# Softmax attention of a four-layer kernel: the probabilities' transposes written into the block-diagonal buffer by the Vector engine, four 32-partition blocks a pair, in place of one transpose and four SyncE transfers

## The chip, the cores and the metric

The kernel runs on one core of one Trainium2 chip. The metric is the time of one execution on the device in microseconds (us): the median of three runs. Engines are named as in the profile: PE (TensorE, with its weight loads PEld), DVE (VectorE), ACT (ScalarE), POOL (GpSimd), and the DMA queue of SyncE (SPq).

## What is computed

Four layers run one after the other over x, 16 sequences of 256 tokens of 128 features, float32: a linear attention (A), a softmax attention with a mixture of experts (M), another linear attention (B), and M again with the same weights.

```python
x = x + _L0_attn_a_ref(_layernorm(x), ...)
x = x + _L0_ffn_ref(_layernorm(x), ...)      # M, first time
x = x + _L0_attn_b_ref(_layernorm(x), ...)
x = x + _L0_ffn_ref(_layernorm(x), ...)      # M, second time
```

The change lies in the attention of M. It attends over the first axis of its input, 16 positions, in 4 heads of 32:

```python
scores = jnp.einsum('bhqd,bhkd->bhqk', q, k) * (1.0 / np.sqrt(hd))
att = jax.nn.softmax(scores, axis=-1)
o = jnp.einsum('bhqk,bhkd->bhqd', att, v)
...
y = _layer_norm(x + _mha(x, Wqkv, bqkv, Wo, bo), g1, be1)
z = _layer_norm(y + _moe(y, Wg, W1, b1, W2, b2), g2, be2)
```

## The kernel before

The 4096 tokens are 32 tiles of 128, worked on as 16 pairs. Each engine has its own program, written out by hand, and the programs meet in semaphores. `attention_block(n, ...)` (n = 0 and 1, its two uses) does the attention part of M, the gate of the experts and the sorting of the tokens by expert; `table` and `experts` follow it.

In `attention_block` every engine runs through numbered bodies (`pipeline`). `has(k)` says that the body works on pair i - k, so an engine's body holds pieces of up to a dozen pairs, in the order in which the code is written. A pair passes through these steps:

- DVE takes the statistics of the tile (`bn`, L517, L1154), POOL makes the shift and scale (L1201 to L1206), ACT normalises (L1033), PE turns the tile (L900), ACT copies it.
- PE makes q, v and k (L890, L892, L946). ACT copies them, and DVE spreads half of k over its heads (L1116, "kd"). PE makes the scores of all heads (L937, waits for kd).
- DVE takes the maximum (L1085), subtracts it (L1103), ACT takes the exponential, DVE sums and inverts (L1141, L1167, L1070) and multiplies (L1089) into `p_x`, 128 partitions by 256.
- DVE transposes `p_x` in blocks of 32 by 32 into `p_c` (L1109). SyncE then copies each group of 32 partitions of `p_c` into its own quarter of `p_t`, the block-diagonal buffer, which is zero elsewhere (L872 to L877). PE multiplies with v (L963), ACT copies, PE multiplies with Wo (L924, L925), ACT copies into `tmp` (L1027).
- DVE takes the statistics of `tmp` (L517, L1098, "agg1"), POOL makes shift and scale, ACT writes the rows to be sorted (L1016), POOL adds x to them (L1213).
- PE and DVE find the expert and the place of each token (L906 to L915; L1065, L1076, L1122 to L1148, L1159), and POOL scatters the two tiles to DRAM (L1220). After the last scatter and a table on DVE, `experts` starts.

Bodies do not run in step: the DVE body that transposes pair p is p + 8, and in that same body stand the maximum of pair p + 1, kd of pair p + 2 and agg1 of pair p - 3. `p_x`, `p_c` and `p_t` have three slots each. In code, what the steps touch:

```python
dve.wait_ge(g["prob"], o + p + 1)
after(dve, p_in[c], uses(p, 3, 64) - 64)
nc.vector.transpose(p_c[:, c, :], p_x[:, c, :, :, :].rearrange("p g a k -> p (g a k)")).then_inc(g["p_c"], 1)
```

Of the kernel before, what the change touches and what calls it, by code (L numbers as in the profile page):

```python
# [29 lines left out]
P = 128  # L30
# [4 lines left out]
PAIRS = NT // 2  # L35
HA = 16
HM, DM = 4, 32
# [18 lines left out]
def pipeline(eng, n, depth, unroll, body, first):  # L56

    assert first >= depth - 1 and (n - first) % unroll == 0

    def peeled(i):
        body(i, i, lambda k: 0 <= i - k < n, lambda k, slots=unroll: (i - k) // slots)
    for i in range(first):
        peeled(i)
    if n > first:
        with eng.Fori(0, (n - first) // unroll) as j:
            for u in range(first, first + unroll):
                body(j * unroll + u, u, lambda k: True,  # L70
                     lambda k, slots=unroll: j * (unroll // slots) + (u - k) // slots)
    for i in range(n, n + depth - 1):
        peeled(i)


def after(eng, sem, count):

    if not (isinstance(count, int) and count <= 0):
        eng.wait_ge(sem, count)


def build(nc, A, out):

    ctx = ExitStack()
    with ctx:
# [3 lines left out]
        def sem(name):  # L89
            return ctx.enter_context(nc.semaphore(name))  # L90
# [79 lines left out]
        p_x = sb("p_x", [P, 3, 2 * HM, 2, 16])  # L170
# [30 lines left out]
        late = sb("late", [P, 6144])  # L201
# [4 lines left out]
        def parts(whole, *shapes):  # L206

            at, cut = 0, []
            for shape in shapes:
                size = int(np.prod(shape))  # L210
                part = whole[:, at:at + size]
                names = "abcdef"[:len(shape)]
                if len(shape) > 1:
                    part = part.rearrange(f"p ({' '.join(names)}) -> p {' '.join(names)}",
                                          **dict(zip(names[1:], shape[1:])))
                cut.append(part)
                at += size
            assert at <= whole.shape[1], at
            return cut
# [14 lines left out]
        hid, = parts(hid_f, (2, FC, 2 * P))  # L234

        k_x, p_t = parts(early, (3, HM, 2 * P), (3, 4, 2 * HM, 32))
        _, q_x, p_c, s16, v_m = parts(late, (2 * P,), (3, 2, 2 * P), (3, 2 * P), (3, 2 * HM, 16), (6, 2, P))
        zt_m, zg_t = zt[:, :, :, :].rearrange("p c n t -> p (c n) t"), z0[:, :, :, :].rearrange("p c n t -> p c (n t)")

        we_t, passed, rows_m, rows_c, ends_m = parts(late, (3, EW), (ET, 1 + E), (ET, E), (ET, E), (E, E))  # L240
# [88 lines left out]
        a = {n[10:]: A[n] for n in A if n.startswith("L0_attn_a_")}  # L329
        f = {n[7:]: A[n] for n in A if n.startswith("L0_ffn_")}  # L330
# [48 lines left out]
        k_cleared, p_cleared = sem("k_cleared"), sem("p_cleared")  # L379
# [30 lines left out]
        def hat(width, lhsT, rhs, bias, dst, **kw):  # L410
# [20 lines left out]
                   for e in (0, 4)]  # L431
# [4 lines left out]
                        parts=[(n * P, P, [(wb_raw[:, m, (c + n) * P:(c + n + 1) * P], centre[:, :])])  # L436
                               for n in range(4)]) for m in range(3) for c in (0, 4)]
# [5 lines left out]
        for h0 in (0, 1, 8, 9):  # L443
            lo = DB * (h0 % 2)
            hats_b.append(dict(width=4 * P, dst=vo[:, h0:h0 + 7:2, :], scale=DB ** -0.5,
                               parts=[(n * P, P, [(wb_t[lo:lo + DB, 2, h0 // 2 + n, :], wb_o[lo:lo + DB, h0 // 2 + n, :])])
                                      for n in range(4)]))
# [370 lines left out]
        def hats_between(n, i):  # L818
# [8 lines left out]
            "stats0", "stats1", "agg0", "agg1", "step", "rstd", "shift", "z0", "z1", "turned0", "turned1", "zt0", "zt1",  # L827
            "qv", "kk", "q", "k", "kd", "v", "s", "max", "centred", "exp", "sum", "prob", "p_c", "att", "att_t", "wo",
            "wo_kept", "gate", "gate_read", "best", "seen", "gone0", "hot", "rank", "placed", "pos", "pay_x")}
        p_in = [sem(f"m_p_in{k}") for k in range(3)]  # L830
        sorted_ = [sem(f"m_sorted{k}") for k in range(PAYS)]
        wb_in = sem("wb_in")
        totals, cleared = sem("m_totals"), sem("m_cleared")
# [14 lines left out]
        def attention_block(n, src_dram, stored_before):  # L848


            o, ob = n * PAIRS, n * M_BODIES
# [3 lines left out]
            def uses(pair, slots, each):  # L855

                return each * (n * len(range(pair % slots, PAIRS, slots)) + pair // slots + 1)

            @on("sync")
            def _(sp):  # L860
                g = m_s
                for sem_, count in stored_before:
                    sp.wait_ge(sem_, count)
                rows = src_dram[:, :].rearrange("(t p) d -> p t d", p=P)
                for k, (lo, hi) in enumerate(G_PARTS):
                    sp.dma_start(xa[:, lo:hi, :], rows[:, lo:hi, :]).then_inc(x_back[k], 16)

                def body(i, s, has, lap):
                    c = i % 3
                    if i == 0:  # L870
                        sp.wait_ge(p_cleared, 2 * n + 2)
                    sp.wait_ge(g["p_c"], o + i + 1)  # L872
                    after(sp, g["att"], o + i - 2)
                    for q in range(4):
                        rows_q = slice(32 * q, 32 * q + 32)
                        sp.dma_start(p_t[rows_q, c, q, :, :], p_c[rows_q, c, :].rearrange("p (g k) -> p g k", k=32))\
                            .then_inc(p_in[c], 16)  # L877
                pipeline(sp, PAIRS, 1, 1, body, PAIRS)

            @on("tensor")  # L880
            def _(pe):
                g = m_s

                def body(i, s, has, lap):
                    if has(1):
                        p = i - 1
# [4 lines left out]
                        for t in range(2):  # L891
                            last = nc.tensor.matmul(QV[:, 256 + t * P:256 + (t + 1) * P], zt_m[:, p % 6, t * P:(t + 1) * P],  # L892
                                                    wf_qkv[:, 2 * D:], start=True, stop=True)
                        last.then_inc(g["qv"], 1)
                    if has(0):
# [3 lines left out]
                        for t in range(2):  # L899
                            last = nc.tensor.transpose(TT[:, t * P:(t + 1) * P], z1[:, i % 3, t, :], ident[:, :])  # L900
                        last.then_inc(g["turned0"], 1)
                    if has(8):
                        p, c = i - 8, (i - 8) % 3
# [6 lines left out]
                    if has(7):  # L910
                        p = i - 7
                        pe.wait_ge(g["zt1"], o + p + 1)
                        after(pe, g["gate_read"], o + p)
                        for t in range(2):
                            last = nc.tensor.matmul(GB[:, t * E:(t + 1) * E], zg_t[:, p % 3, t * P:(t + 1) * P], wg[:, :],  # L915
                                                    start=True, stop=True)
                        last.then_inc(g["gate"], 1)
                    if has(5):
                        p = i - 5
                        pe.wait_ge(g["att_t"], o + p + 1)  # L920
                        after(pe, g["wo_kept"], o + p)
                        for t in range(2):
                            cut = slice(t * P, (t + 1) * P)
                            nc.tensor.matmul(WO[:, cut], att_t[:, p % 3, cut], wf_o[:, :], start=True, stop=False)  # L924
                            last = nc.tensor.matmul(WO[:, cut], zt_m[:, p % 6, cut], rf0[:, :], start=False, stop=True)  # L925
                        last.then_inc(g["wo"], 1)
                    if has(1):
                        p, c = i - 1, (i - 1) % 3
# [4 lines left out]
                        for t in range(2):  # L933
                            for two in range(2):
                                for q in range(4):
                                    at = t * P + 32 * q
                                    last = nc.tensor.matmul(SB[32 * q:32 * q + 32, t * 64:(t + 1) * 64],  # L937
                                                            q_x[:, c, two, at:at + 32],
                                                            k_x[:, c, :, at + 16 * two:at + 16 * two + 16],
                                                            start=(two == 0), stop=(two == 1))  # L940
# [7 lines left out]
                    if has(6):  # L948
                        p = i - 6
# [3 lines left out]
                        for t in range(2):  # L953
                            last = nc.tensor.transpose(TT[:, 256 + t * P:256 + (t + 1) * P], pay[:, p % PAYS, t, 0:D], ident[:, :])
                        last.then_inc(g["turned1"], 1)
                    if has(4):
                        p, c = i - 4, (i - 4) % 3
                        pe.wait_ge(p_in[c], uses(p, 3, 64))
                        pe.wait_ge(g["v"], o + p + 1)
                        after(pe, g["att_t"], o + p)  # L960
                        for t in range(2):
                            for h in range(HM):
                                last = nc.tensor.matmul(AV[DM * h:DM * (h + 1), t * P:(t + 1) * P],  # L963
                                                        v_m[:, p % 6, t, DM * h:DM * (h + 1)], p_t[:, c, :, t * HM + h, :],
                                                        start=True, stop=True)
                        last.then_inc(g["att"], 1)
# [88 lines left out]
            def _(dve):  # L1055
                g = m_s

                def body(i, s, has, lap):
# [3 lines left out]
                    if has(13):  # L1062
                        p = i - 13
# [3 lines left out]
                    if has(8):  # L1067
                        c = (i - 8) % 3
# [4 lines left out]
                    if has(13):  # L1073
                        p, c = i - 13, (i - 13) % 3
# [3 lines left out]
                    if has(11):  # L1078
                        p = i - 11
                        dve.wait_ge(g["wo_kept"], o + p + 1)  # L1080
                        bn([tmp[:, p % 3, 0, :], tmp[:, p % 3, 1, :]], p % 3, 2, g["stats1"])
                    if has(7):
                        p = i - 7
                        dve.wait_ge(g["s"], o + p + 1)
                        nc.vector.tensor_reduce(out=mx[:, p % 3, :], in_=scores, axis=AX.X, op=ALU.max).then_inc(g["max"], 1)  # L1085
                    if has(8):
                        p, c = i - 8, (i - 8) % 3
# [5 lines left out]
                    if has(11):  # L1093
                        p, c = i - 11, (i - 11) % 3
                        dve.wait_ge(g["stats1"], o + p + 1)
                        after(dve, g["step"], ob + p + 7)
                        for k in (2, 3):
                            last = nc.vector.bn_aggr(mvs[:, c, k, :], stats[:, c, k, :])  # L1098
                        last.then_inc(g["agg1"], 1)
                    if has(7):  # L1100
                        p, c = i - 7, (i - 7) % 3
# [2 lines left out]
                                                ALU.subtract).then_inc(g["centred"], 1)  # L1104
                    if has(8):
                        p, c = i - 8, (i - 8) % 3
                        dve.wait_ge(g["prob"], o + p + 1)
                        after(dve, p_in[c], uses(p, 3, 64) - 64)
                        nc.vector.transpose(p_c[:, c, :], p_x[:, c, :, :, :].rearrange("p g a k -> p (g a k)")).then_inc(g["p_c"], 1)  # L1109
                    if has(6):  # L1110
                        p, c = i - 6, (i - 6) % 3
                        if p == 0:
# [6 lines left out]
                    if has(13):  # L1119
                        p = i - 13  # L1120
# [3 lines left out]
                    if has(12):  # L1124
                        p = i - 12
                        after(dve, g["hot"], o + p)
                        nc.vector.tensor_tensor(gone[:, p % 3, 0, :], gone[:, (p - 1) % 3, 1, :], hot[:, (p - 1) % 3, 1, :], ALU.add)
                    if has(13):
                        p = i - 13
# [8 lines left out]
                    if has(7):  # L1138
                        p, c = i - 7, (i - 7) % 3
                        dve.wait_ge(g["exp"], o + p + 1)  # L1140
                        nc.vector.tensor_reduce(out=sums[:, c, :], in_=s16[:, c, :, :], axis=AX.X, op=ALU.add).then_inc(g["sum"], 1)  # L1141
                    if has(12):
                        p = i - 12
# [5 lines left out]
                    if has(1):  # L1149
                        p, c = i - 1, (i - 1) % 3  # L1150
# [5 lines left out]
                    if has(12):  # L1156
                        p = i - 12
# [501 lines left out]
```

## Time and profile before

| | |
|---|---|
| median of three runs | 749.51 us (746.27, 751.47, 749.51) |
| the profiled execution: its time / its span | 745.96 us / 744.0 us |
| busy share of the span: PE, DVE, ACT, POOL | 87%, 68%, 44%, 58% |
| mean granted PE clock | 0.932 of full |
| attention block, first use: first transpose of `p_x` to end of the last scatter | 196.2 to 293.0 us |
| attention block, second use | 537.8 to 631.6 us |

The profile is of one execution. Busy time is the time in which an engine's instruction was at work; an instruction that another engine holds up while it runs is busy too. In a row, "idle before <-" names what ended the idle time just ahead of an instruction. Consecutive instructions of one engine can overlap by a little, so what an instruction takes from its engine is read from start to start.

### The profile page before, as it was taken

The numbers are of one execution on the slowest core, as the hardware profiler recorded it, in microseconds if no ns is written. First come the engines' busy times: TensorE is split into PE (matmuls) and PEld (weight loads), VectorE is DVE, ScalarE is ACT, GpSimd is POOL, SyncE is SP. The second block draws the span as 40 slices with busy tenths as digits, with TensorE's granted clock in tenths as the row PEclk, the third lists the DMA queues.
The fourth block names the chain that finished last, engine by engine and source line by source line (L and its number), as shares of the span: only waits on it lengthen the run. The fifth ranks groups of instructions, "written<-read, shape, count | busy, mean of one in ns | idle before, by whom it ended". The sixth has DMA issues, their size and how long they took to land.

```text
span 744.0 us, 19831 instructions
## 1 busy us (share of the span) xinstructions
PE 647.9 (87%) x5918; PEld 557.8 (75%) x5918; DVE 508.8 (68%) x1987; ACT 324.2 (44%) x861; POOL 434.3 (58%) x951
## 2 busy tenths in 40 slices
PE   4899999986899983899997999998599995699993
PEld 2688888873588863799996777887378874598993
DVE  2578888856889866588884344433789875587884
ACT  2232223311688841455542222221498942355551
POOL 5555555663458885277775433341448887076776
PEclk9899999998999985799999999999799986799997
DMA  7940000004012241333224000000412221222220
GB/s 192 347 159 22 16 14 14 15 22 128 16 31 86 83 164 58 81 85 84 80 57 131 8 23 19 18 21 22 122 38 75 85 81 70 67 87 77 80 71 21
DMA packets 58745, 53.35 MB, mean 72 GB/s; under 512 B 7632, under 2 KB 53628, under 8 KB 58480
## 3 DMA queue, kind: packets, MB, share of 16 engines
q1 hardware_dynamic: 51338, 36.65, 18.1%
q0 software_dynamic: 5568, 12.97, 4.9%
q10 hardware_dynamic: 1766, 2.83, 1.1%
q8 instruction: 37, 0.61, 0.4%
q14 instruction: 36, 0.29, 0.1%
HBM read 31.07 MB, written 19.83 MB: 68 GB/s over the span
## 4 chain that ended last, share of the span: by engine, by line
PE 43%; DVE 23%; POOL 13%; issue 10%; DMA 3%; DVEq 3%; ACT 2%; ACTq 1%; POOLq 1%; SPq 0%
PE wide L1515 4%; PE bank L1501 4%; PE wide L1488 4%; DVE early L753 3%; POOL sorted_dram L1220 3%; DVE hid_f L1405 3%; PE bank L1353 3%; PE bank L946 3%; DVEq L1398 2%; PE bank L937 2%; PE wide L462 2%; PE bank L890 2%; POOL rstd L540 2%; DVE z L544 2%; DVE stats L1401 2%
## 5 line engine op out<-in xcount | busy, mean ns | idle before, releaser
L1353 PE MATMUL bank<-zt,late 128*128 128x128 f32 x624 | 93.1, 291 | 3.3 <-DVE hid_f L1405 1.4
L1310 POOL TENSOR_TENSOR rstd<-var_e,half_neg 128x1 f32<-128x1 f32 x78 | 55.3, 709 | 69.3 <-DVE var_e L1415 65.6
L1353 PEld LDWEIGHTS bank<-zt,late 128*128 128x128 f32 x624 | 79.6, 197 | 11.9 <-issue 4.5
L1220 POOL DMA_INDIRECT sorted_dram<-rows_e,pos x64 | 65.6, 1025 | 21.0 <-issue 15.3
L526 POOL TENSOR_TENSOR both_m<-stats 128x2 f32<-128x2 f32 (+1 forms) x54 | 10.7, 199 | 101.1 <-DVE stats L517 101.1
L1386 ACT ACTIVATE late<-we 128x512 f32 x78 | 49.3, 632 | 30.7 <-PE bank L1353 24.6
L1364 PE MATMUL wide<-late,hid_f 128*128 128x128 f32 x416 | 55.2, 276 | 0.8 <-DVE tmp L1411 0.8
L1364 PEld LDWEIGHTS wide<-late,hid_f 128*128 128x128 f32 x416 | 50.6, 192 | 1.3 <-issue 1.1
L1405 DVE TENSOR_SCALAR hid_f<-bank 128x256 f32<-128x256 f32 x78 | 33.1, 425 | 21.3 <-PE bank L1353 15.3
L540 POOL TENSOR_TENSOR rstd<-spread_m,half_neg 128x2 f32<-128x2 f32 (+1 forms) x54 | 44.9, 832 | 4.2
L1201 POOL TENSOR_TENSOR var_m<-mvs,eps 128x2 f32<-128x2 f32 (+1 forms) x50 | 10.1, 203 | 63.1 <-DVE mvs L1154 31.6
L1314 POOL DMA_INDIRECT out<-xout,dest x39 | 40.8, 1045 | 6.4 <-DVE xout L1422 4.9
L1378 ACT ACTIVATE zt<-bank 128x128 f32<-128x128 f32 x78 | 21.5, 276 | 51.5 <-PE bank L1343 51.1
L1535 ACT ACTIVATE late<-wide 128x1024 f32<-128x1024 f32 x16 | 16.4, 1024 | 61.3 <-PE wide L1488 61.3
L1314 POOL DMA_INDIRECT x_dram<-xout,dest x39 | 40.1, 1027 | 3.6 <-DVE xout L1422 2.6
L1204 POOL TENSOR_TENSOR rstd<-var_m,half_neg 128x2 f32<-128x2 f32 (+1 forms) x50 | 39.9, 798 | 3.9
L1381 ACT ACTIVATE hid_f<-bank 128x256 f32<-128x256 f32 x78 | 29.9, 383 | 25.1 <-PE bank L1353 23.2
L1033 ACT ACTIVATE z<-xa,shift,rstd 128x128 f32<-128x128 f32 x64 | 28.0, 490 | 27.0 <-POOL shift L1206 27.0
L1016 ACT ACTIVATE rows_e<-tmp,shift,rstd 128x128 f32<-128x128 f32 x64 | 28.2, 487 | 26.0 <-POOL shift L1206 25.8
L1427 DVE COPY late<-we 128x640 f32 x78 | 38.0, 487 | 2.0 <-issue 1.1
L1343 PE MATMUL bank<-ident,rows_e 128*128 128x128 f32 x78 | 22.4, 287 | 18.3 <-DMA rows_e<-sorted_dram 18.3
L1565 DVE COPY late<-wide 128x1024 f32<-128x1024 f32 x16 | 19.6, 1225 | 26.0 <-PE wide L1515 26.0
(267 smaller groups left out, 1932.7 us busy)
## 6 DMA issues: line engine op xcount, KB each, us to landing
rows_e<-sorted_dram SPq DMA_DIRECT2D x78, 128.5 KB
xa<-x_dram SPq DMA_DIRECT2D x9, 640.0 KB, 6.3
we<-L_ffn_W SPq DMA_DIRECT2D x16, 256.0 KB
x_dram<-xout SPq DMA_DIRECT2D x32, 128.0 KB, 1.8
early<-late SPq DMA_DIRECT2D x128, 32.0 KB
sorted_dram<-L_attn_a_x ACTq DMA_DIRECT2D x2, 1028.0 KB
rows_e<-L_ffn_b SPq DMA_DIRECT2D x1, 2048.0 KB
sorted_dram<-rows_e,pos POOLq DMA_INDIRECT x64, 2.7
```

Source lines behind the costliest of these rows:

```text
L540: nc.gpsimd.tensor_tensor(rstd[:, slot, w], spread_m[:, slot, 0, w], half_neg[:, w], ALU.pow).then_inc(rstd_made, 1)
L1204: nc.gpsimd.tensor_tensor(rstd[:, c, w], var_m[:, c, w], half_neg[:, w], ALU.pow).then_inc(g["rstd"], 1)
L1220: nc.gpsimd.indirect_dma_start(sorted_dram[n][:, :], bass.IndirectOffsetOnAxis(ap=pos[:, p % 3, t:t + 1], axis=0), pay[:, p % PAYS, t, :], ...
L1310: nc.gpsimd.tensor_tensor(rstd[:, s % 3, 0:1], var_e[:, s % 3, :], half_neg[:, 0:1], ALU.pow).then_inc(g["rstd"], 1)
L1314: nc.gpsimd.indirect_dma_start(target, bass.IndirectOffsetOnAxis(ap=dest[:, c, :], axis=0), xout[:, c, 0, :], None, bounds_check=T - 1, oo ...
L1353: last = nc.tensor.matmul(to[:, (m % 2) * P:(m % 2 + 1) * P], we_t[:, c1, m * P:(m + 1) * P], zt[:, c1, 0, 0:P], start=True, stop=True)
L1364: nc.tensor.matmul(VB[c2][:, 0:P], hid_e[:, c2, m, :], we_t[:, c2, F + m * P:F + (m + 1) * P], start=(m == 0), stop=False)
L1381: nc.scalar.activation(hid_e[:, c1, 0:2, :], HA_[:, 0:256].rearrange("p (m t) -> p m t", m=2), ACT.Relu).then_inc(g["relu_a"], 1)
L1386: nc.scalar.activation(we_t[:, c, 0:F], we[:, bass.ds(e, 1), 0:F].rearrange("p a n -> p (a n)"), ACT.Copy).then_inc(g["w1"], 1)
L1405: nc.vector.tensor_scalar_max(hid_e[:, c1, 2:4, :], HB_[:, 0:256].rearrange("p (m t) -> p m t", m=2), 0.0).then_inc(g["relu_b"], 1)
L1427: nc.vector.tensor_copy(we_t[:, c, F:], we[:, bass.ds(e, 1), F:].rearrange("p a n -> p (a n)"))\
L1488: last = nc.tensor.matmul(XW[:, 512 * k:512 * (k + 1)], gram[:, c2, :], wk[:, 512 * k:512 * (k + 1)], start=True, stop=True)
```

## The change

DVE no longer writes `p_c`. It transposes each group of 32 partitions of `p_x` by itself, straight into that group's quarter of `p_t`: four instructions of 32 partitions by 256 instead of one of 128 by 256. The buffer `p_c`, the three semaphores `p_in` and SyncE's whole loop (4 transfers of 32 KB a pair, 64 in each use of the block) are gone. DVE takes over SyncE's waits: on the cleared buffer, once, and on the product of the pair three before, which read the slot. PE waits for DVE's semaphore `p_c`, which now says that `p_t` is written.

```diff
-        _, q_x, p_c, s16, v_m = parts(late, (2 * P,), (3, 2, 2 * P), (3, 2 * P), (3, 2 * HM, 16), (6, 2, P))
+        _, q_x, s16, v_m = parts(late, (2 * P,), (3, 2, 2 * P), (3, 2 * HM, 16), (6, 2, P))
-        p_in = [sem(f"m_p_in{k}") for k in range(3)]
-                def body(i, s, has, lap):
-                    c = i % 3
-                    if i == 0:
-                        sp.wait_ge(p_cleared, 2 * n + 2)
-                    sp.wait_ge(g["p_c"], o + i + 1)
-                    after(sp, g["att"], o + i - 2)
-                    for q in range(4):
-                        rows_q = slice(32 * q, 32 * q + 32)
-                        sp.dma_start(p_t[rows_q, c, q, :, :], p_c[rows_q, c, :].rearrange("p (g k) -> p g k", k=32))\
-                            .then_inc(p_in[c], 16)
-                pipeline(sp, PAIRS, 1, 1, body, PAIRS)
...
-                        pe.wait_ge(p_in[c], uses(p, 3, 64))
+                        pe.wait_ge(g["p_c"], o + p + 1)
...
+                        if p == 0:
+                            dve.wait_ge(p_cleared, 2 * (n + 1))
                         dve.wait_ge(g["prob"], o + p + 1)
-                        after(dve, p_in[c], uses(p, 3, 64) - 64)
-                        nc.vector.transpose(p_c[:, c, :], p_x[:, c, :, :, :].rearrange("p g a k -> p (g a k)")).then_inc(g["p_c"], 1)
+                        after(dve, g["att"], o + p - 2)
+                        for q in range(4):
+                            rows_q = slice(32 * q, 32 * q + 32)
+                            last = nc.vector.transpose(p_t[rows_q, c, q, :, :].rearrange("p g k -> p (g k)"),
+                                                       p_x[rows_q, c, :, :, :].rearrange("p g a k -> p (g a k)"))
+                        last.then_inc(g["p_c"], 1)
```

On DVE, in one of the full bodies of the attention block, the program of before reads as follows (line, operation, written and read buffers, size, and in brackets the semaphores it waits for):

```order
L1103 TENSOR_TENSOR late<-bank,mx 128x128 [waits m_max]
L1109 STREAM_TRANSPOSE late<-p_x 128x256 [waits m_p_in1,m_prob]
L1116 TENSOR_TENSOR early<-bank,k_mask 64x512 [waits m_s,m_kk]
L1122 TENSOR_TENSOR place<-wide,hot 128x16 [waits m_rank]
L1127 TENSOR_TENSOR gone<-gone,hot 128x8 [waits m_hot]
```

The same place on DVE in the changed kernel (`late` holds `p_c` before, `early` holds `p_t`; line numbers shift):

```order
L1091 TENSOR_TENSOR late<-bank,mx 128x128 [waits m_max]
L1101 STREAM_TRANSPOSE early<-p_x 32x256 [waits m_att,m_prob]
L1101 STREAM_TRANSPOSE early<-p_x 32x256 x3
L1110 TENSOR_TENSOR early<-bank,k_mask 64x512 [waits m_s,m_kk]
L1116 TENSOR_TENSOR place<-wide,hot 128x16 [waits m_rank]
L1121 TENSOR_TENSOR gone<-gone,hot 128x8 [waits m_hot]
```

Three more transposes stand between the subtraction of the maximum and kd, for which PE's scores wait.

On SyncE, at the start of the first use of the block, the queue of before goes from the loads of the tiles into the copies:

```order
L866 DMA xa<-x_dram 128x10x128 x3
L876 DMA early<-late 32x256 [waits m_p_c,p_cleared]
L876 DMA early<-late 32x256 x3
L876 DMA early<-late 32x256 [waits m_p_c]
L876 DMA early<-late 32x256 x3
```

In the changed kernel SyncE goes from the same loads to the weights of layer B:

```order
L865 DMA xa<-x_dram 128x10x128 x3
L1581 DMA early<-L_attn_b_Wq 128x1024 [waits m_s]
L1581 DMA early<-L_attn_b_Wk 128x1024
L1581 DMA early<-L_attn_b_Wv 128x1024
```

These loads stood behind the copies of the last pair and now wait only for the last scores.

## Rows read from the trace of the kernel before

**Rows 1.** Windows: stretch (us), its length, busy time (instructions), PE clock, DMA share, GB/s.

```profile
core 0: us, PE busy (x) PEld busy (x) DVE busy (x) ACT busy (x) POOL busy (x), PEclk, DMA share, GB/s
221.70:267.80 46.10, 44.88 (x688) 38.06 (x676) 40.29 (x220) 37.84 (x120) 39.16 (x64) 1.00 0.27 81
267.80:293.10 25.30, 16.83 (x112) 14.35 (x111) 12.65 (x77) 7.07 (x18) 19.95 (x32) 0.63 0.40 136
```

**Rows 2.** Waits: of PE from 205 to 267 us; of SyncE's queue from 190.

```profile
PEld wide L963 <- issue: 2.5, 13, 0.3
...
SPq L876 <- DVE late L1109: 28.4, 15, 2.4
```

**Rows 3.** Timeline of DVE, part of one body: start (us), duration, line, operation.

```profile
238.68 0.43 DVE L1109 STREAM_TRANSPOSE late<-p_x 128x256 f32<-128x256 f32 x1
239.14 0.69 DVE L1116 TENSOR_TENSOR early<-bank,k_mask 64x512 f32<-64x512 f32 x1
240.43 0.17 DVE L1122 TENSOR_TENSOR place<-wide,hot 128x16 f32<-128x16 f32 x1 [0.60 <-PE wide L908]
...
243.12 0.42 DVE L1089 TENSOR_TENSOR p_x<-late,inv 128x256 f32<-128x256 f32 x1
243.46 0.24 DVE L1098 BATCH_NORM_AGGREGATE mvs<-stats 128x2 f32<-128x6 f32 x2
...
243.79 0.43 DVE L1109 STREAM_TRANSPOSE late<-p_x 128x256 f32<-128x256 f32 x1
```

**Rows 4.** Timeline of DVE, late in the first use, where no kd follows the transpose.

```profile
263.66 0.44 DVE L1109 STREAM_TRANSPOSE late<-p_x 128x256 f32<-128x256 f32 x1
264.06 0.17 DVE L1122 TENSOR_TENSOR place<-wide,hot 128x16 f32<-128x16 f32 x1
```

**Rows 5.** Lines of DVE and one instruction's rows: durations in ns against partitions.

```profile
L1116 DVE TENSOR_TENSOR early<-bank,k_mask x32: 694/694/695, 187.5 to 597.9; 64x512 f32<-64x512 f32 x32
...
L481 DVE SCALAR_TENSOR_TENSOR we<-rows_e,wide x8: 686/688/689, 174.5 to 199.1; 128x512 f32<-128x512 f32 x8
```

**Rows 6.** Timeline of DVE: first and sixteenth transpose of each use.

```profile
196.23 0.43 DVE L1109 STREAM_TRANSPOSE late<-p_x 128x256 f32<-128x256 f32 x1
...
267.80 0.41 DVE L1109 STREAM_TRANSPOSE late<-p_x 128x256 f32<-128x256 f32 x1
...
537.75 0.43 DVE L1109 STREAM_TRANSPOSE late<-p_x 128x256 f32<-128x256 f32 x1
...
606.42 0.41 DVE L1109 STREAM_TRANSPOSE late<-p_x 128x256 f32<-128x256 f32 x1
```

**Rows 7.** Waits of DVE, 196.2 to 267.7 us, then 537.7 to 606.3.

```profile
DVE place L1122 <- PE wide L908: 3.7, 7, 0.8
DVE stats L517 <- ACT tmp L1027: 2.2, 3, 0.9
...
DVE place L1122 <- PE wide L908: 3.9, 7, 0.8
DVE stats L517 <- ACT tmp L1027: 2.9, 3, 1.3
```

**Rows 8.** L1148 grouped over both stretches and singly, with the POOL instruction beside it.

```profile
L1148 DVE TENSOR_TENSOR seen<-seen,rank_w 128x16 f32<-128x16 f32 x11 | 4.1, 369 | 0.4
...
L1148 DVE TENSOR_TENSOR seen<-seen,rank_w x32: 174/252/721, 216.2 to 626.3; 128x16 f32<-128x16 f32 x32
...
226.05 0.73 POOL L1213 TENSOR_TENSOR rows_e<-xa,b2f 128x256 f32<-128x256 f32 x1
...
226.10 0.71 DVE L1148 TENSOR_TENSOR seen<-seen,rank_w 128x16 f32<-128x16 f32 x1
```

**Rows 9.** Timeline of DVE and POOL: the hand-over to the tail, and the last scatter.

```profile
267.64 0.24 DVE L1098 BATCH_NORM_AGGREGATE mvs<-stats 128x2 f32<-128x6 f32 x2
...
268.88 0.20 POOL L1201 TENSOR_TENSOR var_m<-mvs,eps 128x2 f32<-128x2 f32 x1
...
292.07 0.97 POOL L1220 DMA_INDIRECT sorted_dram<-rows_e,pos  x1 [0.30 <-issue]
```

**Rows 10.** Windows: PE less busy, at the full clock and at a lower one.

```profile
536.00:544.00 8.00, 6.60 (x135) 5.12 (x135) 7.52 (x35) 7.66 (x26) 2.83 (x11) 1.00 0.13 31
272.00:280.00 8.00, 8.00 (x66) 6.74 (x66) 3.80 (x22) 3.27 (x9) 6.86 (x14) 0.62 0.70 261
```

## The prediction

> **What bounds the kernel now.** I read the windows first, stage by stage, and only the two uses of the attention block can change. In the middle of the first one three engines are nearly full at once: in 46.1 us PE is busy 44.9, DVE 40.3 and POOL 39.2 [rows 1]. After the last transpose only POOL's scatters go on steadily [rows 1]. Then the waits. Of the copies that the change removes, PE shows nothing: ahead of the product that reads `p_t` it idles 2.5 us over 13 bodies, 0.3 at most, and that is issue time, no transfer [rows 2]. SyncE does wait for DVE, 28.4 us in all [rows 2], and nobody waits for SyncE. So the transfers are hidden; removing them gives nothing on the path. What the change adds is work on DVE, and DVE has little room. From transpose to transpose a full body takes 243.79 - 238.68 = 5.11 us, of which DVE waits 0.60, for PE [rows 3]. Without that wait its body would be 4.5.
>
> **The change part by part.**
>
> *The four transposes.* The duration of one at 128 by 256 is 0.43 us, and kd starts 0.46 behind its start [rows 3]. The trace has none of 32 partitions. For the price by size I take an instruction of the same free size whatever its partitions: 64 by 512 takes 694 ns and 128 by 512 takes 688 [rows 5]. So each new transpose costs what the old one did, and three are added a pair. What each takes from DVE is a spacing, and for that there are three rows. An ordinary instruction of 256 elements gives way after 0.34 (L1089 to L1098) [rows 3]; a transpose followed by an instruction on all partitions after 0.40 [rows 4]; a transpose followed by kd, which lies on partitions 64 and up, after 0.46 [rows 3]. The new ones each begin on other partitions than the one before, as kd does, so I take 0.46 and keep 0.34 as the lower bound. The Trainium skill (VectorE: DVE Perf Modes, section "Two Vector instructions with no wait between them") says the same as a rule: an instruction whose operands start in another group of 32 partitions than the last ones waits until all earlier Vector instructions have finished. By that rule the spacing is the whole duration and the sum stands as below; by the overlap of the 0.40 row it would be 5.4 us less in all. The trace agrees, 0.46 against 0.40.
>
> Between the first and the sixteenth transpose of a use, 196.23 to 267.80 and 537.75 to 606.42 [rows 6], lie 15 bodies. Each gets 3 more spacings: 45 x 0.46 = 20.7 us more DVE work in each use. What the sixteenth itself adds falls into the tail, on an engine that is half idle there [rows 1], and I count it at nothing; uncovered it would be 1.4.
>
> *What absorbs it.* DVE's own waits. In the first stretch they are 3.7 + 2.2 = 5.9 us, in the second 3.9 + 2.9 = 6.8 [rows 7]. They are waits for PE's rank product and for ACT's `tmp`, each released within the body. With a DVE body of 4.5 + 1.4 = 5.9 against PE's 5.11, PE and ACT run ahead and I take these waits as gone.
>
> *A stall that moves.* L1148, 16 elements a partition, takes 174 ns at best and 369 on average in the first stretch [rows 8]. The long ones stand beside POOL's L1213: L1148 begins at 226.10 and ends with it, 226.8 [rows 8]. L1213 follows POOL's shift and scale, which follow agg1, so it starts some 1.7 us after agg1; in the changed body that is during the transposes and kd, and L1148 comes 1.4 later than now. 11 x 0.195 = 2.1 us go away in each use (taken over for the second). The Trainium skill (GPSIMD Engine Reference, section "Specifications") names the contention: the two engines share SBUF interfaces, and DVE instructions with two SBUF inputs feel it. The transposes have one input, kd reads PSUM and one from SBUF and never took over 695 ns [rows 5].
>
> *The tail.* POOL is behind DVE now: the last agg1 of the stretch ends about 267.9 and POOL takes it up at 268.88 [rows 9], 1.0 later. With a slower DVE it would wait for it instead; leaving 0.2 for the hand-over, 0.8 us is caught up. From there to the last scatter, which ends at 293.04 [rows 9], nothing on POOL's way changes.
>
> *The rest.* PE's wait on `p_c` instead of the transfers: it comes earlier than the landing did, nobody was waiting, nothing. DVE's new wait for the product three pairs back: that product is some three bodies old, nothing; behind it would stand kd and so the scores. SyncE's three weight loads start after the last scores instead of behind the last copies; they are needed a layer later, nothing. The DMA share there is 0.27 [rows 1], so other transfers gain little from 64 fewer; nothing.
>
> *Sum.* First use 20.7 - 5.9 - 2.1 - 0.8 = 11.9; second 20.7 - 6.8 - 2.1 - 0.8 = 11.0; together 22.9. On the profiled execution's own 745.96 us (span 744.0) that is 768.9. The median of the three runs, 749.51, lies 3.5 above that execution; how the later runs fall I can't know, and I say 770.
>
> **The rivals.**
>
> *The transposes overlap.* Spacing 0.34: 45 x 0.34 = 15.3, 5.4 less in each use, 758. For it speaks that ordinary instructions do so; against it the two rows behind real transposes. 0.12.
>
> *DVE's waits stay.* If the longer body delays agg1 or kd and what PE and ACT answer comes later by as much, the 12.7 us of waits are not absorbed: 782. Against it: from kd's end to the place where DVE waits for PE's rank there are now 240.43 - 239.83 = 0.6 us in the same body, all of it waiting; but the rank belongs to PE work that is released by the body before, and that one gets longer by 1.4. 0.12.
>
> *PE's clock falls.* A PE body of about 5 us in one of 5.9 is 85% busy. In a stretch with 6.60 of 8 us busy, 82%, the granted clock was 1.00; in the tail, with gaps, it is 0.62 [rows 10], between its two levels of 1.2 and 2.4 GHz. At the lower level a PE body would take up to 10.2 instead of 5.9. Two such bodies in each use add 17: 786. 0.06.
>
> *Not slower: small transposes are cheap.* If a transpose of a quarter of the partitions took a quarter of the time, the four together would cost DVE what the one does, and with the copies hidden the time would stay, 746 to 750. It decides below a spacing of (0.46 + 0.4)/4 = 0.21, where the waits of 5.9/15 = 0.4 a body cover the rest. The rows of 64 and 128 partitions speak against it, but neither is a transpose. 0.06. A gain has no mechanism that I can find, since nothing waits for the transfers; 0.02 for one unseen.
>
> **How the numbers follow.** The forecast, DVE becomes the bound and each spacing is the full duration, has 0.62 and runs from 764 to 777. With the first two rivals 756 to 782 holds 0.8 and more: 758 less some scatter below, 782 with no wait absorbed above. A measurement of this kernel tells about 1% from no change, 742 to 757. Within it lie the cheap transposes (0.06) and a slice of the overlap (0.02): 0.08. Faster 0.02, slower 0.90.
>
> **What would show it.** In the profile of the changed kernel: 128 transposes of 32 by 256, about 0.43 long, 0.46 from start to start (overlap: 0.34; cheap: far under 0.2); full DVE bodies of about 5.9 us with no wait for L908 or for `tmp` (if those waits stay, rival two); first to sixteenth group of transposes 71.6 + 12.7 in the first use; L1148 near 174 ns throughout; PE idle about 0.8 a body and waiting for kd, its clock at 1.00; POOL waiting for agg1 in every body; a tail of about 25 us as before. The prediction is wrong if the two uses together grow by less than 15 or more than 35 us, or if the time moves in another layer.

## The result: 2.7% slower, and the profile after

The changed kernel takes 768.25 us (median of 10 runs, 766.31 to 770.48) against 746.72 for the kernel before (10 runs, 744.76 to 751.47). The ratio is 1.027, 95% interval 1.025 to 1.030. The profiled execution took 767.18 us, its span 765.0, 21.0 more than before.

| profiled execution | before | after |
|---|---|---|
| span | 744.0 | 765.0 |
| first use: first transpose to sixteenth | 71.57 | 81.76 |
| sixteenth to the end of the last scatter | 25.24 | 25.13 |
| second use: first transpose to sixteenth | 68.67 | 78.18 |
| sixteenth to the end of the last scatter | 25.20 | 25.08 |
| both uses together | 190.7 | 210.15 |

Between the first and the sixteenth transposes the two uses grew by 10.2 + 9.5 us, and their tails became 0.2 shorter in all. So 19.5 of the 21.0 us lie in the block. The other 1.5 lie outside it, in code that did not change. Outside it the profiled executions of the kernels below differ by up to 7 us from each other, so in what follows a kernel is judged by the stretches of this table, taken from its trace, beside its run times.

The windows of the changed kernel answer to [rows 1], over the stretch in which POOL scatters and DVE transposes (columns as there):

```profile
221.70:276.50 54.80, 48.22 (x713) 40.84 (x712) 53.05 (x262) 39.34 (x126) 40.91 (x69) 1.00 0.21 72
```

DVE is busy 53.05 of 54.8 us, 97%, where it was 87%. PE falls from 97% to 88%, and its clock stays at 1.00. The timeline of DVE in a full body answers to [rows 3]. Rows of one kind that follow each other are merged, with their count; the time is then that from the first start to the last end:

```profile
227.72 1.78 DVE L1101 STREAM_TRANSPOSE early<-p_x 32x256 f32<-32x256 f32 x4
229.53 0.69 DVE L1110 TENSOR_TENSOR early<-bank,k_mask 64x512 f32<-64x512 f32 x1
230.25 0.17 DVE L1116 TENSOR_TENSOR place<-wide,hot 128x16 f32<-128x16 f32 x1
230.34 0.47 DVE L1121 TENSOR_TENSOR gone<-gone,hot 128x8 f32<-128x8 f32 x1
...
233.31 0.24 DVE L1086 BATCH_NORM_AGGREGATE mvs<-stats 128x2 f32<-128x6 f32 x2
...
233.64 1.78 DVE L1101 STREAM_TRANSPOSE early<-p_x 32x256 f32<-32x256 f32 x4
```

From group to group are 5.92 us. L1116, the old L1122, has no wait ahead of it any more. L1121 takes 0.47 us in this body. POOL's sum of x and b2f, the old L1213, runs beside it and ends with it, at 230.8:

```profile
230.06 0.73 POOL L1207 TENSOR_TENSOR rows_e<-xa,b2f 128x256 f32<-128x256 f32 x1
```

The durations of the transposes, from the view of their line (min/median/max in ns):

```profile
L1101 DVE STREAM_TRANSPOSE early<-p_x x128: 400/435/443, 194.8 to 626.7; 32x256 f32<-32x256 f32 x128
```

Four take 1.78 us together, so the spacing, from the start of one to the start of the next, is (1.78 - 0.43)/3 = 0.45. The waits in the first use, of DVE (all that there are, against [rows 7]) and then of PE and of POOL:

```profile
DVE mvs L1148 <- issue: 0.2, 1, 0.2
...
PE bank L925 <- DVE early L1110: 8.2, 12, 1.9
...
POOL sorted_dram L1214 <- ACT rows_e L1004: 7.4, 8, 0.9
```

DVE waits for nobody, and PE waits for kd 12 times in 15 bodies. POOL's waits for agg1 are three early ones; later it waits inside its body, for ACT's rows. The groups of DVE by line, first use, for the two small instructions, each with two SBUF inputs, that run beside POOL's sum in some bodies (answering to [rows 8]; x11 | busy us, mean ns | idle us before):

```profile
L1121 DVE TENSOR_TENSOR gone<-gone,hot 128x8 f32<-128x8 f32 x11 | 3.4, 305 | 0.0
...
L1142 DVE TENSOR_TENSOR seen<-seen,rank_w 128x16 f32<-128x16 f32 x11 | 2.1, 187 | 0.4
```

The same group of the kernel before, for the line that became L1121:

```profile
L1127 DVE TENSOR_TENSOR gone<-gone,hot 128x8 f32<-128x8 f32 x11 | 2.3, 205 | 0.0
```

### The profile page after: what moved, and what is told of

It is laid out like the page before. It is cut to its first block, busy times and chain, and to the rows that moved or that the text cites. A ratio compares the mean times of both kernels' runs of the same rounds, so it can differ in the third digit from the quotient of the medians.

```text
span 765.0 us, 19770 instructions
## 1 busy us (share of the span) xinstructions
PE 651.0 (85%) x5918; PEld 560.7 (73%) x5918; DVE 544.6 (71%) x2083; ACT 323.9 (42%) x861; POOL 433.7 (57%) x951
## 4 chain that ended last, share of the span: by engine, by line
DVE 29%; PE 28%; POOL 17%; issue 15%; DMA 3%; DVEq 3%; ACT 3%; ACTq 1%; POOLq 1%; SPq 0%
POOL sorted_dram L1214 5%; PE wide L1509 4%; PE bank L1495 4%; PE wide L1482 4%; DVE early L753 3%; POOL rstd L1198 3%; DVE hid_f L1399 3%; DVE early L1101 2%; PE bank L1347 2%; DVEq L1392 2%; DVE stats L1395 2%; POOL rstd L540 2%; DVE z L544 2%; DVE late L1421 2%; DVE stats L517 2%
## 5 line engine op out<-in xcount | busy, mean ns | idle before, releaser
L1304 POOL TENSOR_TENSOR rstd<-var_e,half_neg 128x1 f32<-128x1 f32 x78 | 54.8, 702 | 72.5 <-DVE var_e L1409 68.9
L1347 PEld LDWEIGHTS bank<-zt,late 128*128 128x128 f32 x624 | 80.3, 198 | 11.9 <-issue 4.7
L1101 DVE STREAM_TRANSPOSE early<-p_x 32x256 f32<-32x256 f32 x128 | 55.4, 433 | 1.3
L1195 POOL TENSOR_TENSOR var_m<-mvs,eps 128x2 f32<-128x2 f32 (+1 forms) x50 | 10.1, 202 | 70.9 <-DVE mvs L1148 37.0
```

The costliest lines, as they stand in the source:

```text
L1101: last = nc.vector.transpose(p_t[rows_q, c, q, :, :].rearrange("p g k -> p (g k)"), p_x[rows_q, c, :, :, :].rearrange("p g a k -> p (g a k)"))
L1304: nc.gpsimd.tensor_tensor(rstd[:, s % 3, 0:1], var_e[:, s % 3, :], half_neg[:, 0:1], ALU.pow).then_inc(g["rstd"], 1)
L1347: last = nc.tensor.matmul(to[:, (m % 2) * P:(m % 2 + 1) * P], we_t[:, c1, m * P:(m + 1) * P], zt[:, c1, 0, 0:P], start=True, stop=True)
```

## The experiments

The theory is that DVE's instruction time is the whole cost: three more spacings a body on an engine that had 0.4 us of waiting a body to give. In the tables and views below a "body" runs from one pair's first transpose to the next pair's; there are 15 of them in each use. The rivals are that the removed copies gave or cost something, that the transposes hurt by delaying kd, and, on the size, that the start partitions set the spacing. Each kernel ran beside the kernel before on the same chip.

### Is it the instructions, or the copies?

First, the kernel before with only its transpose split. SyncE still copies.

```diff
-                        nc.vector.transpose(p_c[:, c, :], p_x[:, c, :, :, :].rearrange("p g a k -> p (g a k)")).then_inc(g["p_c"], 1)
+                        for q in range(4):
+                            rows_q = slice(32 * q, 32 * q + 32)
+                            last = nc.vector.transpose(p_c[rows_q, c, :], p_x[rows_q, c, :, :, :].rearrange("p g a k -> p (g a k)"))
+                        last.then_inc(g["p_c"], 1)
```

> The kernel before, with its one transpose of 128 partitions split into four of 32 into p_c; the SyncE copies into p_t stay as they are. Theory (the extra DVE instructions are the whole cost, the copies were hidden): as slow as the changed kernel, 768 us within 2, ratio to before 1.027, first to sixteenth group of transposes about 82 us in the first use, spacing 0.447. Rival (dropping the copies gave something back that the slower DVE hides, or cost something): outside 766 to 770.

Measured: 769.72 us, ratio 1.030 (1.026 to 1.034), span 765.0 like the changed kernel's. First to sixteenth group 81.79 and 78.18 us, against 81.76 and 78.18. Its body:

```profile
227.79 1.78 DVE L1111 STREAM_TRANSPOSE late<-p_x 32x256 f32<-32x256 f32 x4
```

The split alone gives the whole loss: with the 128 copies and without them, the stretches agree within 0.03 us.

Second, the other half alone: the changed kernel with the old, single transpose and no copies.

```diff
-        _, q_x, s16, v_m = parts(late, (2 * P,), (3, 2, 2 * P), (3, 2 * HM, 16), (6, 2, P))
+        _, q_x, p_c, s16, v_m = parts(late, (2 * P,), (3, 2, 2 * P), (3, 2 * P), (3, 2 * HM, 16), (6, 2, P))
...
-                        for q in range(4):
-                            rows_q = slice(32 * q, 32 * q + 32)
-                            last = nc.vector.transpose(p_t[rows_q, c, q, :, :].rearrange("p g k -> p (g k)"),
-                                                       p_x[rows_q, c, :, :, :].rearrange("p g a k -> p (g a k)"))
-                        last.then_inc(g["p_c"], 1)
+                        nc.vector.transpose(p_c[:, c, :], p_x[:, c, :, :, :].rearrange("p g a k -> p (g a k)")).then_inc(g["p_c"], 1)
```

> The changed kernel with DVE's one transpose of 128 partitions into p_c as before, and no copies: p_t is never filled, so the probabilities do not reach the product (left out: the diagonal blocks of p_t). PE waits for DVE only. Theory: the copies cost the path nothing, 746.7 us within 2, ratio 1.000. Rival (the copies' landing or their DMA traffic did hold something): 743 or less.

Measured: 750.05 us in the median of 10 runs, ratio 1.002 (0.9995 to 1.004). First to sixteenth 71.57 and 68.43, against 71.57 and 68.67 before. The copies were hidden. The median lies outside the 2 us that I allowed around 746.7, though its ratio to the kernel before is not distinguishable from 1, and nothing came of the rival's 743; the two uses are the same length in the trace within 0.5 us.

### How much of each transpose counts?

The changed kernel with `range(3)` and with `range(2)` in place of `range(4)`.

```diff
-                        for q in range(4):
+                        for q in range(3):
```

> The changed kernel with only three of the four transposes a pair (left out: the last quarter of p_t). Theory: DVE is the bound with four, so one transpose less gives back its spacing in all 30 bodies, 30 x 0.447 = 13.4 us less: 755. Rival (only part of the DVE time is on the path, since PE waits for kd alone): 760 or more.

> The changed kernel with only two of the four transposes a pair (left out: two quarters of p_t). Theory: one extra spacing against before, 13.4 us in all, against DVE waits of 5.9 + 6.8 = 12.7 us that absorb it where they lie: between 746.7 and 750, not the 741 that a straight line from four over three would give, since PE and POOL become the bound again. Rival (waits aren't absorbed): 753 or more.

| transposes a pair | 1 (no copies) | 2 | 3 | 4 |
|---|---|---|---|---|
| both uses, first transpose to last scatter | 191.2 | 192.2 | 202.1 | 210.15 |
| DVE's waits, first to sixteenth transpose, first / second use | 6.7 / 6.2 | 1.0 / 1.6 | 0.2 / 0.2 | 0.2 / 0.0 |
| mean ns of L1121 and of L1142, first use | 205, 381 | 160, 307 | 415, 265 | 305, 187 |
| run time, median | 750.05 | 752.35 | 759.12 | 768.25 |

(The waits are those of DVE's waits view. L1121 and L1142 are the changed kernel's line numbers.) Two transposes cost 1 us over one, as the theory had it: the 13.4 us of instructions go mostly where DVE waited, and its waits shrink from 12.9 to 2.6 us. The third costs 9.9, the fourth 8.0. With two, the run time of 752.35 (ratio 1.005, 1.002 to 1.007) is above the 750 that I had expected as the upper end and just under the rival's 753. The uses are 1.5 us longer than before; the rest lies outside the block.

For three I had expected 755, the rival 760 or more, and it was 759.12 (ratio 1.016, 1.012 to 1.020), nearer the rival: 8.0 us of the full 13.4 came back in the block. Waiting is not the reason, since DVE waits 0.2 us at most in each use, with three as with four. The reason lies mostly in the last four of the 15 bodies. In the first use they last 5.35, 5.35, 5.34 and 4.40 us with four transposes, and 5.36, 5.35, 5.35 and 4.40 with three, so there one transpose less gave nothing. One of these bodies of the kernel with three, on DVE:

```profile
257.17 1.32 DVE L1101 STREAM_TRANSPOSE early<-p_x 32x256 f32<-32x256 f32 x3
259.34 0.71 DVE L1121 TENSOR_TENSOR gone<-gone,hot 128x8 f32<-128x8 f32 x1
262.53 1.32 DVE L1101 STREAM_TRANSPOSE early<-p_x 32x256 f32<-32x256 f32 x3
```

and on POOL:

```profile
257.92 0.20 POOL L1195 TENSOR_TENSOR var_m<-mvs,eps 128x2 f32<-128x2 f32 x1
259.29 0.73 POOL L1207 TENSOR_TENSOR rows_e<-xa,b2f 128x256 f32<-128x256 f32 x1
260.95 1.02 POOL L1214 DMA_INDIRECT sorted_dram<-rows_e,pos  x1 [0.92 <-ACT rows_e L1004]
```

POOL's next L1195 starts at 263.27, 5.35 us after this one. In between stand its shift and scale, the sum, the wait for ACT's rows and two scatters; ACT in turn starts these rows when POOL's shift is there. So POOL's round takes 5.35 us without waiting for DVE, and DVE is held to it through L1121, which does not end before POOL's sum does. With four transposes L1121 takes 0.24 us in such a body: there DVE's own work fills nearly the whole 5.35, and with one transpose less the stall grows and fills it again. Over both uses L1121 and L1142 take 4.2 us longer with three transposes than with four, most of the 5.4 that did not come back. So DVE's instruction time is the bound in most bodies of the changed kernel, and in these late ones POOL's round is as long.

### Why 0.45 from start to start?

All four transposes of a pair on partitions 0 to 31, source and destination; the count and the size stay.

```diff
-                            rows_q = slice(32 * q, 32 * q + 32)
+                            rows_q = slice(0, 32)
```

> The changed kernel with all four transposes of a pair reading partitions 0 to 31 of p_x and writing partitions 0 to 31 of p_t (left out: the other three groups of partitions). Same count and size, but none starts on other partitions than the one before. Theory (each change of the start partition makes an instruction wait for the one before to finish): spacing about 0.40 as behind the one transpose that was followed by an instruction on all partitions, not 0.447; 3 x 30 x 0.047 = 4.2 us less than the changed kernel, 764. Rival (a transpose takes its full duration whatever follows): spacing 0.447, 768. Second rival (like ordinary instructions of 256 elements): spacing 0.34, 758.

Measured: 761.52 us, ratio 1.016 (1.012 to 1.020). First to sixteenth 77.03 and 74.04. Its timeline:

```profile
230.58 1.40 DVE L1101 STREAM_TRANSPOSE early<-p_x 32x256 f32<-32x256 f32 x4
232.01 0.69 DVE L1110 TENSOR_TENSOR early<-bank,k_mask 64x512 f32<-64x512 f32 x1
```

The run time lies between the 764 of the theory and the 758 of the second rival; the rows tell more. Spacing (1.40 - 0.43)/3 = 0.32, against 0.45. So the start partitions do set it, and by more than I expected: 0.13 a transpose, not 0.047. A row of transposes on the same partitions packs as tightly as ordinary instructions do, and the 0.40 of [rows 4] was no measure for it. Over 45 spacings that would be 5.8 us a use; 4.7 and 4.1 came, and most of the rest is missing because three of the last four bodies last 5.35 us here too, with L1121 at 0.62.

Then the order 0, 1, 3, 2, so that the last transpose begins on partition 64 as kd does.

```diff
-                        for q in range(4):
+                        for q in (0, 1, 3, 2):
```

> The changed kernel with the quarters transposed in the order 0, 1, 3, 2, so that the last one starts on partition 64 as kd does. Nothing left out. Theory of the start partitions: kd starts about 0.04 to 0.05 earlier behind the last transpose (0.40 instead of 0.45), 28 bodies, 1.3 us less in all, hardly to be told by time but by the rows. Rival: no difference in the rows.

Measured: 769.88 us, ratio 1.029 (1.026 to 1.033); first to sixteenth 81.77 and 78.17. The rows show no difference:

```profile
226.23 1.78 DVE L1101 STREAM_TRANSPOSE early<-p_x 32x256 f32<-32x256 f32 x4
228.04 0.69 DVE L1110 TENSOR_TENSOR early<-bank,k_mask 64x512 f32<-64x512 f32 x1
```

The rival holds: kd starts 0.03 behind the last end whether the last transpose begins on partition 96, on 64 or, in the run ahead of this one, on 0. kd reads PSUM from partition 64, while DVE's last reading of PSUM, the scores, began at partition 0. The Trainium skill (VectorE: DVE Perf Modes, section "Two Vector instructions with no wait between them") keeps the start partition apart for SBUF and PSUM, which would hold kd here too. The rows agree, but a kernel that changed kd's PSUM partitions was not tried.

### Is kd the place where it hurts?

PE waits 8.2 us for kd in the first use of the changed kernel. Here the transposes stand behind kd.

```diff
-                    if has(8):
-                        ...
-                        last.then_inc(g["p_c"], 1)
                     if has(6):
                         ...
                                                 ALU.mult).then_inc(g["kd"], 1)
+                    if has(8):
+                        ...
+                        last.then_inc(g["p_c"], 1)
```

> The changed kernel with the four transposes behind kd (L1110) instead of ahead of it, nothing left out. In the changed kernel PE waits 8.2 us for kd in the first use. Theory (DVE is full, PE's wait is only where PE's spare time shows): the same time, 768 within 2. Rival (the transposes cost because they delay kd, and with it the scores): 760 or less.

Measured: 771.39 us, ratio 1.033 (1.028 to 1.037); both uses, first transpose to last scatter, 210.5 against 210.15. The waits of PE in the first use:

```profile
PE bank L942 <- ACT rows_e L1004: 5.8, 8, 1.5
PE bank L925 <- DVE early L1099: 1.2, 2, 0.9
```

The wait for kd fell from 8.2 to 1.2 us and nothing became faster: PE's spare time only shows at another place. The run time missed the expected 766 to 770 by 1.4, on a chip on which the kernel before took 748.32. In its trace the part outside the block is 4 us longer than in the changed kernel's.

### Who lengthens L1121?

POOL's sum (L1207 in the changed kernel) moved ahead of its shift and scale.

```diff
+                    if has(8):
+                        ...
+                                                b2f[:, :].unsqueeze(1).to_broadcast([P, 2, D]), ALU.add).then_inc(g["pay_x"], 1)
                     if has(0) or has(9):
                         ...
-                    if has(8):
-                        ...
-                                                b2f[:, :].unsqueeze(1).to_broadcast([P, 2, D]), ALU.add).then_inc(g["pay_x"], 1)
```

> The changed kernel with POOL's sum of x and b2f (L1207) ahead of its shift and scale in each body instead of behind. Nothing left out. In the changed kernel DVE's L1121 averages 305 ns in the first use against 163 for its like L1064, beside L1207, and POOL waits for the agg1 of DVE in every full body. Theory (L1121 is held up by L1207): L1121 falls to about 165 ns and whatever DVE instruction with two SBUF inputs stands beside the new place, L1077 or L1064, grows instead; 0 to 3 us less, 765 to 768. Rival: L1121 stays at 305.

Measured: 773.72 us, ratio 1.035 (1.032 to 1.038). The groups of DVE in the first use:

```profile
L1121 DVE TENSOR_TENSOR gone<-gone,hot 128x8 f32<-128x8 f32 x11 | 1.7, 158 | 0.0
```

L1121 falls from 305 to 158 ns and no other small instruction grows by more than 11 ns there, not even L1064, one of the two that I had expected to grow; so POOL's sum was what held it. The time still goes the wrong way, against my 765 to 768. DVE now waits for ACT's `tmp` again, 0.8 us in each use, the late bodies last about 5.46 us instead of 5.35, and the sixteenth group to the last scatter takes 26.67 and 26.12 us instead of 25.1. POOL's sum now stands between agg1 and the shift that ACT waits for; that this is the reason was not tested.

## Why the prediction was right, and where its terms were off

- **The copies are hidden, removing them gives nothing.** Right, and shown from both sides: 0.03 us with the split, a ratio of 1.002 without it.
- **A transpose of 32 partitions costs what one of 128 does.** Right: 435 ns in the median against 0.43 us.
- **The spacing is 0.46.** 0.45 was measured, 45 x 0.45 = 20.1 instead of 20.7 in each use. The reason given, that each begins on other partitions, holds; without it the spacing is 0.32.
- **DVE becomes the bound.** Right in most bodies, and shown by the split alone. In the late bodies of each use POOL's round of 5.35 us is as long as DVE's, which the prediction did not have. With four transposes the two are about equal, so the forecast did not suffer from it.
- **DVE's waits are absorbed.** Right. Of the 5.9 us in the first use 0.2 are left, in the second nothing of 6.8. With two transposes, nearly all of one extra spacing disappears into them.
- **The stall beside POOL's sum goes away, 2.1 us a use.** Only partly. L1148, now L1142, did fall, by 11 x (369 - 187) = 2.0, but L1127, now L1121, grew by 11 x (305 - 205) = 1.1. The step that failed is the time at which POOL's sum would start. I had it 1.7 us after agg1, during the transposes and kd. But 1.7 is the time from POOL's first instruction on agg1. POOL was still at the scatters of the body before, as it was in the kernel before already, and L1207 starts 2.4 us after agg1 has ended (227.6 to 230.06 in the body shown), which reaches past kd into L1121. In the second use the two terms are 1.8 and 0.7.
- **The tail catches up 0.8 us.** Wrong. It was 0.1 in each use. The mistake is in the step "POOL would wait for agg1": in the late bodies POOL is held inside its own body by ACT's rows, 0.92 us each time, so it is still behind at the hand-over. Its round there lasts 5.35 us, the same as DVE's body, so it never gains on DVE. The last agg1 of the stretch ends at about 276.6 and POOL takes it up at 277.50, 0.9 later, where it was 1.0 before:

```profile
276.40 0.24 DVE L1086 BATCH_NORM_AGGREGATE mvs<-stats 128x2 f32<-128x6 f32 x2
...
277.50 0.20 POOL L1195 TENSOR_TENSOR var_m<-mvs,eps 128x2 f32<-128x2 f32 x1
```

- **The sum, 11.9 + 11.0 = 22.9.** 10.1 + 9.4 = 19.5 was measured in the block, 3.4 less. In the first use, first to sixteenth, the terms now known give 20.1 - 5.7 (waits) - 1.5 (stalls, the 0.6 by which L1076, now L1064, became shorter included) = 12.9, and 10.2 was measured. The windows show where the rest is:

```profile
196.23:267.80 71.57, 69.72 (x1031) 57.34 (x1029) 63.14 (x317) 58.29 (x186) 50.27 (x92) 1.00 0.22 63
```

```profile
194.80:276.56 81.76, 70.92 (x1031) 57.70 (x1029) 79.11 (x362) 58.19 (x186) 49.82 (x93) 1.00 0.14 50
```

DVE's busy time grew by 16.0 and its idle time shrank by 5.8. The transposes were busy 19.5 more (6.5 before, 26.0 after), with 0.6 of idle time between them, which makes their 20.1. The rest of DVE was therefore busy 3.5 less, of which the stalls explain 1.5, and idle 6.4 less, of which the waits view lists 5.7. What remains of the busy time, 2.0 us or 0.13 a body, I read as overlap. In the body shown L1131 starts 0.08 behind L1127 (230.74 and 230.82), before that one has ended, and by 0.08 or 0.09 it does so in every body of both uses. Before, its like started 0.23 behind (L1133 at 240.64, L1137 at 240.87), with 0.06 of idle time between them, in 14 of the 20 bodies that have both; in 13 of these DVE had waited ahead of L1122 just before. So absorbing a wait gave a little more than its length. This was read from the rows, and why the two stand farther apart behind a wait was not tested.

- **The rivals.** Overlapping transposes: excluded, 0.45. DVE's waits stay: excluded. PE's clock falls: it stayed at 1.00 while DVE transposes, PE being busy 88%. Cheap small transposes: excluded by 435 ns.
- **770 us.** The sum gave 768.9 for an execution like the profiled one, which took 767.18: 3.4 too much in the block, and 1.7 more of run time that came from outside it. That the two partly cancel is luck. The 1.1 put on top for the median came out: the changed kernel's median lies 1.1 above its profiled execution.

## What to carry to other kernels

A transfer that no engine waits for is worth nothing, however many there are; replacing it by instructions puts their whole time on an engine, less what that engine waits today. That holds while this engine is the slowest: in the late bodies here, where POOL's round was as long, taking a transpose away gave nothing. Cutting this transpose by partitions made four instructions of the same 0.43 us each, so one over 128 partitions became four times the time. Before moving work to an engine, count its idle time a body where the work goes, and treat a wait of the other engines for it as a symptom: here moving the transposes out from ahead of kd removed 7 us of PE's wait and no time.

## What the hardware showed that was not expected

- Transposes that begin on the same partitions follow each other every 0.32 us, those that begin on different ones every 0.45 us, at the same duration of 0.43. I had expected 0.40 for the first.
- A DVE instruction of 8 elements a partition with two SBUF inputs takes 158 to 163 ns, and 305 or 415 on average where it meets a POOL instruction that adds two SBUF tensors. It ends with POOL's: 259.34 + 0.71 against 259.29 + 0.73. In this way POOL's round paced DVE in the late bodies, though in the program neither instruction waits for the other, and the waits view showed nothing of it. Which of several such instructions pays depends on how long DVE's body is: L1142 with one or two transposes, L1121 with three or four.
